# Picking one of 50 type terms per edge: a mask added in PSUM and a maximum, in place of a product and a sum

**Trace summary.** One profiled execution on the slowest core, in us unless ns is written; L12 is line 12 of the kernel. 1 busy time (PEld: TensorE's weight loads), 2 busy tenths in 40 slices (PEclk: granted clock), 3 DMA queues, 4 the chain that ended last, 5 costly groups with the idle time before them and its releaser, 6 DMA issues.

```text
span 17880.2 us, 481184 instructions
## 1 busy us (share of the span) xinstructions
PE 11544.5 (65%) x137166; PEld 9203.6 (51%) x137167; DVE 13475.3 (75%) x45850; ACT 9077.7 (51%) x30201; POOL 7486.8 (42%) x7093
## 2 busy tenths in 40 slices
PE   5976677767765535555553666777776666777775
PEld 3666666666654533333332665555554665555554
DVE  6777777777771118888888677888888667888888
ACT  0077777777763315555553233555555333555554
POOL 0077777777777763333331001333332001333332
PEclk9978877787776665555555787555555787555555
DMA  1000000000009965555554566444444566444444
GB/s 58 0 3 2 2 2 2 2 2 3 2 22 335 348 201 178 170 172 171 172 170 128 174 231 214 144 143 142 143 144 127 181 229 209 144 143 143 143 144 126
DMA packets 1085910, 2267.06 MB, mean 127 GB/s; under 512 B 280643, under 2 KB 683459, under 8 KB 959940
## 3 DMA queue, kind: packets, MB, share of 16 engines
q1 hardware_dynamic: 811716, 1842.86, 31.0%
q0 software_dynamic: 272384, 404.21, 8.4%
HBM read 1442.36 MB, written 804.09 MB: 126 GB/s over the span
## 4 chain that ended last, share of the span: by engine, by line
PE 26%; issue 25%; DVE 23%; POOL 12%; DMA 6%; DVEq 6%; ACT 1%; SPq 1%; POOLq 0%; ACTq 0%
POOL sorted_records L674 6%; PE bank L1836 6%; POOL arena L686 6%; PE bank L1760 5%; DMA arena<-tail_one_hots 5%; PE bank L1641 3%; PE bank L1802 3%; DVE arena L1433 3%; DVE arena L1427 3%; DVEq L1437 3%; DVE arena L1095 2%; DVE type_sum L1359 2%; DVE arena L1416 1%; DVE arena L1368 1%; PE bank L1779 1%
## 5 line engine op out<-in xcount | busy, mean ns | idle before, releaser
L707 POOL DMA_INDIRECT arena<-tail_rows,idx_c x2880 | 3026.5, 1051 | 8035.4 <-PE bank L1836 4411.5
L674 POOL DMA_INDIRECT sorted_records<-arena x3232 | 3459.4, 1070 | 1858.4 <-issue 958.9
L1836 PE MATMUL bank<-arena 128*128 128x65 bf16 x34560 | 2389.0, 243 | 2306.1 <-DVE arena L1433 2272.3
L1836 PEld LDWEIGHTS bank<-arena 128*128 128x128 bf16 x34560 | 1972.3, 129 | 3265.1 <-issue 1273.2
L831 ACT ACTIVATE arena<-arena,expo 128x65 f32<-128x65 f32 x11520 | 3036.1, 334 | 11.7
L1760 PE MATMUL bank<-arena 128*128 x34560 | 2129.3, 233 | 1225.4 <-DMA arena<-tail_one_hots 498.5
L748 ACT ACTIVATE arena<-arena 128x98 bf16<-128x98 bf16 x9696 | 2775.2, 374 | 0.0
L1760 PEld LDWEIGHTS bank<-arena 128*128 128x128 bf16 x34560 | 2026.8, 114 | 1328.2 <-issue 1298.6
L1368 DVE CUSTOM_DVE_ANT_0 arena<-bank,arena 128x512 bf16<-128x512 f32 x2880 | 1987.1, 690 | 477.7 <-PE bank L1802 323.8
L787 ACT COPY arena<-bank 128x256 f32<-128x256 f32 x2880 | 1078.0, 374 | 2275.2 <-PE bank L1760 2266.9
L1802 PE MATMUL bank<-lg_rows,pick 24*128 24x512 bf16 x2880 | 1715.3, 596 | 590.5 <-issue 579.6
(11 more groups left out here) (271 smaller groups left out, 18416.8 us busy)
## 6 DMA issues: line engine op xcount, KB each, us to landing
tail_rows<-arena SPq DMA_DIRECT2D x360, 1056.0 KB
arena<-tail_one_hots SPq DMA_DIRECT2D x240, 1024.0 KB, 7.2
arena<-head_one_hots SPq DMA_DIRECT2D x240, 1024.0 KB, 5.0
arena<-edge_one_hots SPq DMA_DIRECT2D x960, 256.0 KB, 2.7
arena<-tail_lo_rows SPq DMA_DIRECT2D x120, 1024.0 KB
tail_one_hots<-arena SPq DMA_DIRECT2D x120, 1024.0 KB, 10.4
arena<-head_lo_rows SPq DMA_DIRECT2D x120, 1024.0 KB, 6.6
head_one_hots<-arena SPq DMA_DIRECT2D x120, 1024.0 KB, 8.8
```

The costliest lines, as they stand in the source:

```text
L674: g.indirect_dma_start(out=rec_d, out_offset=bass.IndirectOffsetOnAxis(ap=dest8[k][:, s:s + 1], axis=0), in_=rec8[k][:, 4 * s:4 * s + 4], ...
L707: g.indirect_dma_start(out=gin[u * CH + k], out_offset=None, in_=rows_d, in_offset=bass.IndirectOffsetOnAxis(ap=idx_c[u % 2][:, k:k + 1], ...
L1836: ins = t.matmul(banks[5 + n % 2][:, 0:W0], edge_oh[n // 2][:, (n % 2 * R + r) * P:(n % 2 * R + r + 1) * P], cut, start=r == 0 and k == 0, ...
```

**Starting point.**

| | us |
|---|---|
| median of 3 runs | 17866.44 |
| lowest, highest | 17863.63, 17875.97 |
| the profiled execution's own time | 17881.92 |
| its span | 17880.2 |
| vector engine (DVE) busy in the span | 13475.3 (75%) |
| TensorE (PE) busy | 11544.5 (65%) |
| ScalarE (ACT) busy | 9077.7 (51%) |
| GpSimd (POOL) busy | 7486.8 (42%) |
| mean granted TensorE clock | 0.654 of full speed |

**Computes.**

```python
rel_e = relation_emb[edge_type]                       # 50 types
def agg(emb):
    a_input = concatenate([emb[head], emb[tail]])
    h = a_input @ fc_w.T + fc_b
    e = sum(h * rel_e, axis=-1)                       # = head term[head, type] + tail term[tail, type]
    e = where(e > 0, e, 0.2 * e)
    m = segment_max(e, head); ex = exp(e - m[head])
    w = ex / segment_sum(ex, head)[head]
    return segment_sum(emb[tail] * w[:, None], head) + emb
for _ in range(2):
    emb = agg(emb); emb = emb / norm(emb)
```

**Change tried.** The type of each edge's column is stored to memory as rows (`head_type_rows`) by a third pass of the transposition that already exists for tail and head places. In each chunk it is loaded broadcast to 50 partitions, and the vector engine compares it with the partition's number in place, which gives a type one-hot with types on the partitions. TensorE multiplies it with a 50x50 matrix that is 0 on the diagonal and -1.0e25 elsewhere, as a fourth matmul into the same PSUM columns. The vector engine then takes the maximum over the 50 columns, one instruction for each pair of groups. The product with the one-hots and the sum over a chunk are gone.

```diff
+            link(v.tensor_scalar(other_type[:], identity[0:RELS, 0:RELS], -NEG, NEG, ALU.mult, ALU.add))
...
+                    if p and not last(m, CHUNKS + 1):
+
+                        if not first(m, 2):
+                            sp.wait_ge(z_mm, QG // 2 * (p - 1) + CH // 2 * (m - 1))
+                        chunk = 0 if last(m, CHUNKS) else m
+                        sp.dma_start(type_oh[u % 2], ht_d[bass.ds(chunk * CCOLS, CCOLS), :].rearrange("c p -> (c p)")
+                                     .unsqueeze(0).to_broadcast([RELS, CHW])).then_inc(type_in[u % 2], 16)
...
-            for h in range(HALVES):
-                sp.wait_ge(lo_copied, 2 * (HALVES + h + 1))
-                sp.dma_start(hl_d[h * HCOLS:(h + 1) * HCOLS, :].rearrange("(b q) p -> q b p", q=P),
-                             hlo_rows.rearrange("q (b p) -> q b p", p=P)).then_inc(lo_saved, 16)
-            sp.wait_ge(lo_saved, 16 * 2 * HALVES)
+            for n, table in ((1, hl_d), (2, ht_d)):
+                for h in range(HALVES):
+                    sp.wait_ge(lo_copied, 2 * (n * HALVES + h + 1))
+                    sp.dma_start(table[h * HCOLS:(h + 1) * HCOLS, :].rearrange("(b q) p -> q b p", q=P),
+                                 hlo_rows.rearrange("q (b p) -> q b p", p=P)).then_inc(lo_saved, 16)
+            sp.wait_ge(lo_saved, 16 * 3 * HALVES)
...
-                        dve.wait_ge(z_red, CHUNKS * (p - 1) + m + 1)
+                        dve.wait_ge(z_red, QG // 2 * (p - 1) + CH // 2 * (m + 1))
...
-                def types(m):
-                    if not first(m, 1):
-                        dve.wait_ge(z_sel, QG // 2 * (p - 1) + CH // 2 * m)
-                    v.tensor_tensor(head_toh.rearrange("p (t s) -> p t s", s=CCOLS),
-                                    type_rep[:].rearrange("p (t s) -> p t s", s=CCOLS),
-                                    type_h[:, bass.ds(m * CCOLS, CCOLS)].unsqueeze(1).to_broadcast([P, RELS, CCOLS]),
+                def types(m, i, u):
+
+                    before = (CHUNKS // 2 + 1 - u % 2) * (p - 1)
+                    dve.wait_ge(type_in[u % 2], 16 * (before + 2 * i + u // 2 + 1))
+                    v.tensor_scalar(type_oh[u % 2], type_oh[u % 2], iota_col[0:RELS, :], None,
                                     ALU.is_equal).then_inc(toh_ready, 1)
 
                 def select(m, n):
 
-                    zb = QG // 2 * (p - 1)
-                    dve.wait_ge(z_mm, zb + CH // 2 * m + n + 1)
-                    if n == 0:
-                        dve.wait_ge(toh_ready, CHUNKS * (p - 1) + m + 1)
-                        if not first(m, 1):
-                            dve.wait_ge(z_red, CHUNKS * (p - 1) + m)
-                    cols = 2 * R * RELS
-                    v.tensor_tensor(head_sel[:, n * cols:(n + 1) * cols].rearrange("p (s t) -> p s t", t=RELS),
-                                    banks[n % 2][:, 0:cols].rearrange("p (s t) -> p s t", t=RELS),
-                                    head_toh.rearrange("p (t s) -> p s t", s=CCOLS)[:, 2 * R * n:2 * R * (n + 1), :],
-                                    ALU.mult).then_inc(z_sel, 1)
-
-                def terms(m):
-                    dve.wait_ge(z_sel, QG // 2 * (p - 1) + CH // 2 * (m + 1))
-                    if not first(m, 1):
+                    dve.wait_ge(z_mm, QG // 2 * (p - 1) + CH // 2 * m + n + 1)
+                    if n == 0 and not first(m, 1):
                         dve.wait_ge(lg_step, lg_at(p, m - 1, 1))
-                    v.tensor_reduce(type_sum[:], head_sel.rearrange("p (s t) -> p s t", t=RELS), AX.X, ALU.add).then_inc(z_red, 1)
+                    v.tensor_reduce(type_sum[:, n * 2 * R:(n + 1) * 2 * R],
+                                    banks[n % 2][:, 0:2 * R * RELS].rearrange("p (s t) -> p s t", t=RELS),
+                                    AX.X, ALU.max).then_inc(z_red, 1)
...
-                            if p:
-                                types(m)
...
                         if p and s % 2 and at.valid(0):
                             select(m, s // 2)
+                        if p and s == 4 and at.valid(0):
+                            types(m + 1, i if u < RING - 1 else i + 1, (u + 1) % RING)
...
-                    if p and at.valid(0):
-                        terms(m)
                 index(0, 0, 0)
                 dve.sem_inc(h_begin, 1)
+                if p:
+                    types(0, 0, 0)
...
-                    at_least(pe, z_sel, zb + CH // 2 * m + n - 1)
+                    at_least(pe, z_red, zb + CH // 2 * m + n - 1)
+                    if n == 0:
+                        pe.wait_ge(toh_ready, (CHUNKS + 1) * (p - 1) + m + 1)
                     for gr in (2 * n, 2 * n + 1):
                         for r in range(R):
                             for k in range(3):
                                 ins = t.matmul(banks[n % 2][:, ((gr % 2) * R + r) * RELS:((gr % 2) * R + r + 1) * RELS],
                                                head_oh[u][:, (gr * R + r) * P:(gr * R + r + 1) * P],
                                                php[:, bass.ds(tiles[gr] * (3 * RELS) + k * RELS, RELS)],
-                                               start=k == 0, stop=k == 2)
+                                               start=k == 0, stop=False)
+                            ins = t.matmul(banks[n % 2][:, ((gr % 2) * R + r) * RELS:((gr % 2) * R + r + 1) * RELS],
+                                           type_oh[u % 2][:, (gr * R + r) * P:(gr * R + r + 1) * P], other_type[:],
+                                           start=False, stop=True)
...
+            lo_as_rows(2, lambda h: type_h[:, h * HCOLS:(h + 1) * HCOLS])
```

More of the change, by code:

```diff
@@ L92, in build @@
     hl_d = dram("head_lo_rows", (COLS, P), BF16)
+    ht_d = dram("head_type_rows", (COLS, P), BF16)
     toht_d = dram("tail_one_hots", (CHUNKS * P, CH * R * P), BF16)
@@ L120, in build @@
         pick = sb("pick", [3 * CH, CH * P], BF16)
+        other_type = sb("other_type", [RELS, RELS], BF16)
         params = sb("params", [P, 4])
@@ L182, in build @@
         A_JUNK = A_THIRD + 2 * R * W0 // 2
[L183 to L186, removed]
+        A_TOH = A_JUNK + R * P // 2
+        A_HEND = A_TOH + 2 * CH * R * P // 2
+        A_HRAW = A_TOH
         A_HEND0 = A_HRAW + 2 * CH * R * P // 2
@@ L259, in build @@
         junk_max = part(A_JUNK, R * P // 2, BF16)
-        head_sel = part(A_SEL, CCOLS * RELS)
-        head_toh = part(A_TOH, CCOLS * RELS // 2, BF16)
+        type_oh = [view[0:RELS, :] for view in ring(A_TOH, 2, CHW // 2, BF16)]
         emb_t = [part(A_EMT + n * TAB * P, TAB * P)[0:D + 1, :] for n in range(2)]
@@ L413, in build @@
         gathered = [sem(f"gathered{n}") for n in range(RING)]
+        type_in = [sem(f"type_in{n}") for n in range(2)]
         toh_ready = sem("toh_ready")
         z_mm = sem("z_mm")
-        z_sel = sem("z_sel")
         z_red = sem("z_red")
@@ L867, in _ @@
             lo_copies(1, hlo_rows)
+            lo_copies(2, hlo_rows)
             head_phase(0)
@@ L1528, in _ @@
             pieces([g3[:, :, n] for n in range(3)], rg, rest)
-            dve.wait_ge(lo_copied, 4 * HALVES)
-            dve.wait_ge(lo_saved, 16 * 2 * HALVES)
+            dve.wait_ge(lo_copied, 6 * HALVES)
+            dve.wait_ge(lo_saved, 16 * 3 * HALVES)
             head_phase(0)
@@ L1728, in lo_as_rows @@
                 for h in range(HALVES):
-                    pe.wait_ge(lo_flat, n * HALVES + h + 1 if n == 0 else HALVES + 1)
+                    pe.wait_ge(lo_flat, h + 1 if n == 0 else HALVES + 1)
                     at_least(pe, lo_copied, 2 * (n * HALVES + h))
```

**Outcome.** Change in run time: +6.5%.

| | before | after |
|---|---|---|
| median | 17865.03 us (17853.99 to 17875.97, 4 runs) | 19026.23 us (19023.35 to 19033.37, 4 runs) |
| span of the profiled execution | 17880.2 us | 19031.6 us |
| DVE busy in the span | 13475.3 us (75%) | 12927.1 us (68%) |
| PE busy in the span | 11544.5 us (65%) | 13630.6 us (72%) |

The kernel became slower by 1,161 us: ratio 1.0651, 95% interval 1.0632 to 1.0669. The forecast was 17,450 us.

What follows compares the result with a forecast made beforehand. The vector engine was taken to bound the head phases, TensorE close behind and leading after the change. 17,866 - 430 (head phases) + 15 (third transposition) = 17,451, so 17,450 us; range 17,200 to 17,720 us.

Steps and rivals of the forecast that it cites:

- The vector engine bounds the head phases, with TensorE close behind: Two relational head phases: vector engine busy 20.0 us, TensorE 16.8 us, of 23.7 us a chunk.
- 6.1 us of vector work go and 3.4 us come, 2.7 us less a chunk: Vector engine, per chunk: products, sum and one-hot building removed; four maxima (2.1 us) and a comparison (1.29 us) added.
- 32 more matmuls of 50 columns at 49 ns each, 1.6 us of TensorE a chunk: TensorE in the head phases: mask matmuls beside the present 96 raise its busy time to 18.4 us a chunk.
- 1.8 us of the 2.7 us show, 430 us in all, and the new load of type rows has no price: Head phases: period falls to 21.9 us over 240 chunks; the 0.4 MB type broadcast a chunk is left unpriced.
- 15 us for the third transposition: Ahead of the head phases: third transposition of a column array runs once, adding 15 us.
- The strongest way to the other side: TensorE paces and 1.6 us a chunk are added, 18,260 us: Head phases: TensorE's order paces, vector gain becomes waiting, 1.6 us times 240 added; slower by over 0.2% had chance 0.09.

**Why the prediction was wrong.**

**The main cause.** The change gave each edge column (128 edges, 32 columns a chunk) a mask matmul over 50 rows of the array, between matmuls over 128 rows. Each passage from one to the other makes TensorE wait 0.11 us, twice a column, 0.22 us times 32 columns = 7.0 us a chunk. With the mask padded to 128 rows, and the broadcast and the comparison with it, a column fell from 0.39 to 0.17 us and the kernel from 19,026 to 17,697 us. With the rows left at 50 but eight masks in a row, so that there are 4 such pairs of passages in a chunk instead of 32, it fell to 17,975 us. The first takes away all of these passages and gives back 1,329 us, the second seven eighths of them and gives back 1,051 us. A mask over 72 rows showed no wait beside its neighbours of 128 (0.17 us a column, 17,810 us).

The Trainium skill, "TensorEngine Tiling (Array Packing)", section "Tiling Modes", states that a change of tiling mode drains TensorE, and lists modes of 128, 64 and 32 rows. If a matmul of 50 rows counts as one of 64 and a matmul of 72 rows as one of 128, the traces agree with it, with a wait of 0.22 us a column in the one case and none in the other. That the wait is this drain is a reading; the runs show that it hangs on the number of rows and on how often that changes.

**Step by step.**

- *The vector engine bounds the head phases, with TensorE close behind.* Right for the kernel before. The forecast put the vector engine at 20.0 us and TensorE at 16.8 us of a chunk's 23.7 us, by dividing a stretch of 2,840 us by 120 chunks; that stretch takes in some 420 us ahead of the head phase. Inside the phase a chunk takes 22.6 us, with 19.8 us of the vector engine and 16.2 us of TensorE. This changes the lead by 0.4 us and not the argument.
- *6.1 us of vector work go and 3.4 us come, 2.7 us less a chunk.* Right within 0.2 us. A maximum took 571 ns (forecast 530) and a comparison 1,275 ns (forecast 1,290), which gives 3.56 us and a net of 2.5 us.
- *32 more matmuls of 50 columns at 49 ns each, 1.6 us of TensorE a chunk.* This is the step that failed, and it turned the sign. I took the price from the rate at which 128-row matmuls follow each other and did not see that the new one has another number of rows. TensorE's busy time rose from 861.47 / 1,200 x 22.57 = 16.2 us a chunk to 1,112.90 / 1,200 x 26.45 = 24.5 us: 8.3 us, of which 32 x 42 ns = 1.3 us are the masks and 7.0 us the passages. TensorE now sets the pace, with over 92% of the stretch from 12,000 to 13,200 us busy (busy us of PE, PEld, DVE, ACT and POOL, then granted clock, DMA share, GB/s):

```profile
12000.00:13200.00 1200.00, 1112.90 (x12123) 738.30 (x12122) 787.75 (x2622) 584.62 (x1940) 349.05 (x361) 0.50 0.46 138
```

- *1.8 us of the 2.7 us show, 430 us in all, and the new load of type rows has no price.* Too high by a factor of about two and a half, even where the passages are gone: with the mask over 128 rows the gain was 166 us, with no mask matmul at all 155 us. In round 1 a chunk without mask took 1.6 us less than before, near the forecast; in round 2 nothing was won. The difference is an idle stretch of the vector engine at the turn of the loop, once in four chunks, that grew in round 2 from 2.3 to 11.5 us; over 30 turns that is 276 us by estimate. With the type rows not loaded it was 7.5 us, and the kernel without mask took 17,605 us. The loads cost 33 us with the 128-row mask and 104 us without mask. The traces show what the engine does there: it stops behind the loop's branch, and in round 2 a second time a few instructions further on, and this second stop ends 1.5 to 1.6 us after an 8 KB packet of the `instruction` queue, in every turn looked at. With the type loads that packet started 9.7 us after the branch, without them 6.0 us (kernels without mask). This points to the engine waiting for its own instructions, which the loads delay. It is read from the traces; no run moved the code or the branch, and why round 2 has the second stop and round 1 has not stays open.
- *15 us for the third transposition.* About right: the clearing of the accumulator at the start of the first head phase, at 6,709.97 us before, starts at 6,720.99 us after, 11 us later.
- *The strongest way to the other side: TensorE paces and 1.6 us a chunk are added, 18,260 us.* The mechanism is the one that came: TensorE took over the pace and the vector engine's gain turned into waiting. Its size was wrong for the same reason as in the sum, and so the range ended 1,300 us too low.

Of the 1,576 us between the forecast of 17,450 us and the result, 1,329 us went with the passages, and the other 247 us are the gain of the vector engine that did not reach the end.

**What to carry to other kernels.**

Before a matmul is priced by its neighbours' rate, compare the number of array rows that it uses with theirs, not only its count of streamed columns. If it contracts over fewer rows (50 against 128 cost a wait here, 72 against 128 did not), pad it with zero rows to the neighbours' size, or gather such matmuls behind each other: the first gave back 1,329 us here and the second 1,051 us. When the engine that bounds a stretch is relieved and the next one is loaded by together more than the lead between them (3.6 us a chunk here, against 2.7 us taken off and 1.6 us put on in the forecast), the next one's cost has to be known to the same accuracy.

**What the runs showed of the hardware.**

- A passage between 50-row and 128-row matmuls costs about 0.11 us at a granted clock of 0.50 (1.2 GHz), in either direction; between 72 and 128 rows no such wait shows. The same is to be seen in the kernel before: its 24-row matmul of 512 columns starts at 12,000.27 us and the next 128-row matmul at 12,000.80 us, 0.53 us later, where 512 columns at the 42 ns for 50 columns of this trace would be 0.43 us by estimate.
- At the branch of the loop the vector engine stopped for 2 to 7 us on average in these kernels, and where it stopped a second time (5.3 us with the 128-row mask, 7.0 us without mask, 4 us in both without the type loads) the stop ended 1.5 to 1.6 us after an 8 KB packet of the `instruction` queue.
- Adding 32 full-row matmuls of 50 columns to each chunk cost little: 17,697 us with them, 17,709 us without, with the type loads in both; without the loads 17,664 and 17,605 us, 59 us more. In the first pair the granted clock of 12,000 to 13,200 us was 0.58 with the masks and 0.51 without:

```profile
12000.00:13200.00 1200.00, 933.72 (x15093) 689.29 (x15093) 974.05 (x3264) 726.95 (x2412) 436.50 (x454) 0.58 0.58 202
```

```profile
12000.00:13200.00 1200.00, 928.31 (x13538) 661.90 (x13535) 992.91 (x3326) 743.03 (x2463) 442.95 (x461) 0.51 0.58 174
```

Between the two levels of 1.2 and 2.4 GHz, the kernel with more matmuls spent more of its time at the upper one, while its TensorE was busy 933.72 us against 928.31 us. That the faster clock paid for the added matmuls is a reading of these rows; no run isolated what raised it.
